# Last layer's rows loaded by groups, sending merged into the experts' stage, second bias moved from TensorE to DVE

### Which function is being tuned?

```
def _L1_gnn_ref(...):
    ...
    for l in range(n_layers):
        agg = jax.ops.segment_sum(h[src], dst, num_segments=n) / deg
        h = jax.nn.relu(agg @ W_agg[l] + h @ W_self[l] + b_hid[l])
    return h @ W_out + b_out

def _L1_ffn_ref(h, gate_w, gate_b, w1, b1, w2, b2):
    ...
    C = max(1, math.ceil(CAPACITY_FACTOR * T / E))
    ...
    buf = jnp.zeros((E, C, D), dtype=h.dtype).at[idx, pos_safe].set(x, mode='drop')
    hmid = jax.nn.relu(jnp.einsum('ecd,edf->ecf', buf, w1) + b1[:, None, :])
    ybuf = jnp.einsum('ecf,efd->ecd', hmid, w2) + b2[:, None, :]
    ...
...
x = x + _L1_gnn_ref(_layernorm(x, axis=-1), ...)
x = x + _L1_ffn_ref(_layernorm(x, axis=-1)[None], ...)[0]
```

### What was edited?

- `fetch` is gone. Inside the "go" stage SP loads `H` in seven DMAs, one a group, behind the weight and the bias (`feed`); DVE waits for a group's own semaphore before it fills that group's first tile. "go" is now written out group by group, without a hardware loop (`straight=True`).
- `moe1_send` is gone as a stage. Its 49 indirect DMAs are the first thing that POOL does in `moe1`. SP loads the biases and both experts' weights of the first pair at the start of the stage, then waits for `sent`, then loads the rows of both. `hid` lies on the memory of `xn`.
- The second bias is loaded on all partitions (1024 KB), PE's ninth call for a tile is gone, and DVE's copy to `y` is an addition of that bias.

```
+            for i in range(NG):
+                ts = slice(G * i, G * i + G)
+                sp.dma_start(g.H[:, ts, :], tiles_of(g.hout)[:, ts, :]).then_inc(group_in[i], 16)
...
         def fill(dve, dst, t):
+            if t % G == 0:
+                dve.wait_ge(group_in[t // G], 16)
...
+                  straight=True, feed=feed)
...
-def moe1_send(g, xn, put):
...
-def moe1(g):
+def moe1(g, xn, put):
...
-        hid = sb("hid", [P, FC, SLOTS])
+        hid = xn[:, 0:FC * SLOTS // D, :].rearrange("p t d -> p (t d)").rearrange("p (f c) -> p f c", f=FC)
...
-        b1, b2 = sb("b1", [P, NE, FC]), sb("b2", [1, NE, D])
+        b1, b2 = sb("b1", [P, NE, FC]), sb("b2", [P, NE, D])
...
+            def weights(e, e2):
+                for dst, src in ((w1[:, e2], w1v), (w2[:, e2], w2v)):
+                    sp.dma_start(dst, src[:, bass.ds(e, 1)].rearrange("p a k c -> p (a k) c")).then_inc(loaded[e2], 16)
...
-                if not first:
-                    sp.wait_ge(out_done, (e - 1) * ST)
+                if first:
+                    if e2 == 0:
+                        weights(0, 0)
+                        weights(1, 1)
+                        sp.wait_ge(sent, 16 * NT)
+                    sp.dma_start(rows[:, e2], slots[:, e]).then_inc(loaded[e2], 16)
+                    return
+                sp.wait_ge(out_done, (e - 1) * ST)
...
+            for t in range(NT):
+                n = P if t < NT - 1 else LAST
+                pool.indirect_dma_start(g.slots, bass.IndirectOffsetOnAxis(put[0:n, t:t + 1], 0),
+                                        xn[0:n, t, :], None).then_inc(sent, 16)
...
-                        nc.tensor.matmul(ps[0:n, 4 + st % 4, 0:D], hid[:, k, st * P:st * P + n], w2[:, e2, k, :],
-                                         start=k == 0, stop=False)
-                    nc.tensor.matmul(ps[0:n, 4 + st % 4, 0:D], g.ones[0:1, 0:n], tile_b2(e), start=False,
-                                     stop=True).then_inc(out_done, 1)
+                        ins = nc.tensor.matmul(ps[0:n, 4 + st % 4, 0:D], hid[:, k, st * P:st * P + n], w2[:, e2, k, :],
+                                               start=k == 0, stop=k == FC - 1)
+                    ins.then_inc(out_done, 1)
...
-                    dve.tensor_copy(y[0:n, e2, st, :], ps[0:n, 4 + st % 4, 0:D]).then_inc(out_kept, 1)
+                    dve.tensor_tensor(y[0:n, e2, st, :], ps[0:n, 4 + st % 4, 0:D], tile_b2(e, n), ALU.add).then_inc(out_kept, 1)
...
+            dve.wait_ge(small, 32)
...
-                fetch(g)
...
-                    moe1_send(g, xn, put)
-                moe1(g)
+                    moe1(g, xn, put)
```

More of the change, by code:

```diff
@@ L508, in __init__ @@
                  finish=None, finisher="act", store=None, links=0, setup_dve=None, keep=None, extra=(),
-                 stores_turned=False, xt=None, width=P, w=None, last=None, only=None, beside=None, straight=False):
+                 stores_turned=False, xt=None, width=P, w=None, last=None, only=None, beside=None, straight=False, feed=None):
         nc = g.nc
@@ L550, in _ @@
                     sp.dma_start(dst, src).then_inc(loaded, 16)
+                if feed:
+                    feed(sp)
                 if store:
@@ L2468, in gnn_out, with feed @@
         bias = s.enter_context(g.nc.sbuf_tensor("go_bias", [P, D], F32))
+        group_in = [s.semaphore(f"go_group_in{i}") for i in range(NG)]
+        def feed(sp):
+            for i in range(NG):
+                ts = slice(G * i, G * i + G)
+                sp.dma_start(g.H[:, ts, :], tiles_of(g.hout)[:, ts, :]).then_inc(group_in[i], 16)
         def fill(dve, dst, t):
+            if t % G == 0:
+                dve.wait_ge(group_in[t // G], 16)
             dve.tensor_tensor(tile_at(g.X, t), tile_at(g.X, t), bias[:, :], ALU.add)
@@ L2477, in gnn_out @@
         NodeStage(g, "go", s, KD, D, [(0, KD, g.inp["L1_gnn_W_out"])], None, fill=fill, finish=finish,
-                  finisher="dve", extra=[(bias[:, :], every_partition(g.inp["L1_gnn_b_out"]))])
+                  finisher="dve", extra=[(bias[:, :], every_partition(g.inp["L1_gnn_b_out"]))],
+                  straight=True, feed=feed)
 def moe1_rows(g, xn, logits):
@@ L2599, in moe1 @@
         xt = sb("xt", [P, KD, SLOTS])
-        hid = sb("hid", [P, FC, SLOTS])
+        hid = xn[:, 0:FC * SLOTS // D, :].rearrange("p t d -> p (t d)").rearrange("p (f c) -> p f c", f=FC)
         y = sb("y", [P, 2, ST, D])
-        b1, b2 = sb("b1", [P, NE, FC]), sb("b2", [1, NE, D])
+        b1, b2 = sb("b1", [P, NE, FC]), sb("b2", [P, NE, D])
+        sent, = sems(nc, s, "n1", "sent")
         ps = s.enter_context(nc.psum_tensor("n1_ps", [P, 8, 512], F32))
@@ L2607, in moe1, with tile_b2 @@
         rows_of = lambda st: P if st < ST - 1 else CAP - (ST - 1) * P
-        def tile_b2(e):
-            return b2[:, bass.ds(e, 1), :].rearrange("p a c -> p (a c)")
+        def tile_b2(e, n):
+            return b2[0:n, bass.ds(e, 1), :].rearrange("p a c -> p (a c)")
         def pairs(engine, body):
@@ L2621, in _ @@
             sp.dma_start(b1[:, :, :], g.inp["L1_ffn_b1"].rearrange("e (k p) -> p e k", p=P)).then_inc(small, 16)
-            sp.dma_start(b2[:, :, :], g.inp["L1_ffn_b2"].rearrange("(a e) d -> a e d", a=1)).then_inc(small, 16)
+            sp.dma_start(b2[:, :, :], g.inp["L1_ffn_b2"].rearrange("(a e) d -> a e d", a=1).broadcast_to([P, NE, D])).then_inc(small, 16)
             w1v = g.inp["L1_ffn_w1"].rearrange("e (k p) c -> p e k c", p=P)
             w2v = g.inp["L1_ffn_w2"].rearrange("e (k p) c -> p e k c", p=P)
+            def weights(e, e2):
+                for dst, src in ((w1[:, e2], w1v), (w2[:, e2], w2v)):
+                    sp.dma_start(dst, src[:, bass.ds(e, 1)].rearrange("p a k c -> p (a k) c")).then_inc(loaded[e2], 16)
             def body(i, e2, first):
                 e = 2 * i + e2
-                if not first:
-                    sp.wait_ge(out_done, (e - 1) * ST)
+                if first:
[6 more added lines that the diff above has]
+                sp.wait_ge(out_done, (e - 1) * ST)
                 for dst, src in ((rows[:, e2], slots), (w1[:, e2], w1v), (w2[:, e2], w2v)):
```

### What did one profiled run look like?

How to read it: one execution, slowest core, us unless ns; L and a number is a source line. 1 busy time by engine, 2 the same in 40 slices (tenths; PEclk the granted TensorE clock), 3 DMA queues, 4 the chain that set the end, 5 groups by cost and what they waited for, 6 DMA issues and landing times. The chain is left out here.

```text
span 5881.4 us, 69602 instructions
## 1 busy us (share of the span) xinstructions
PE 4185.6 (71%) x18152; PEld 3096.4 (53%) x18152; DVE 2758.6 (47%) x7297; ACT 1982.0 (34%) x5006; POOL 2240.3 (38%) x2356
## 2 busy tenths in 40 slices
PE   3567667677723059972319999999999995739992
PEld 2344444444413048861117777777768884616551
DVE  5777777788776121114317777433333332600104
ACT  0355545555522013320016666333333332201112
POOL 0276656666667767767760000100011000030004
PEclk9766766766665559986759999999999998769996
DMA  2344464443320237752113333533353333021213
GB/s 74 108 137 122 122 207 122 122 122 105 79 75 0 73 113 215 213 168 81 32 26 95 100 100 102 181 102 102 102 167 110 96 96 100 3 87 58 86 36 94
DMA packets 622335, 608.11 MB, mean 103 GB/s; under 512 B 151624, under 2 KB 545385, under 8 KB 621955
## 3 DMA queue, kind: packets, MB, share of 16 engines
q1 hardware_dynamic: 504540, 336.87, 19.2%
q0 software_dynamic: 110320, 259.57, 15.2%
q10 hardware_dynamic: 7096, 7.33, 0.4%
HBM read 432.93 MB, written 171.37 MB: 103 GB/s over the span
## 5 line engine op out<-in xcount | busy, mean ns | idle before, releaser
L1972 PE MATMUL gl_ps<-hp,gl_wide 128*128 128x512 f32 x7203 | 1737.1, 399 | 222.6 <-ACT gl_wide L2031 216.2
L1972 PEld LDWEIGHTS gl_ps<-hp,gl_wide 128*128 128x128 f32 x7203 | 1346.7, 188 | 555.8 <-ACT gl_wide L2031 220.3
L2031 ACT CAST gl_wide<-gl_adj 128x512 fp32r<-128x512 uint8 (+2 forms) x1274 | 757.5, 596 | 998.4 <-PE gl_ps L1972 707.9
L1332 POOL DMA_INDIRECT adj<-value,place x832 | 853.6, 1026 | 334.1 <-issue 267.3
L2031 DVE CAST gl_wide<-gl_adj 128x512 fp32r<-128x512 uint8 (+2 forms) x637 | 262.0, 412 | 724.8 <-PE gl_ps L1972 665.8
L1073 PE MATMUL gs_ps<-X,gs_ohf 128*128 128x260 f32 x896 | 425.7, 598 | 179.2 <-DVE X L1184 125.1
L958 POOL DMA_INDIRECT X<-gtable,gs_idx x448 | 442.2, 987 | 240.3 <-issue 124.4
L1934 POOL DMA_DIRECT2D parts<-gl_parts x98 | 57.1, 583 | 1225.8 <-DVE gl_parts L2111 1215.2
L958 POOL DMA_INDIRECT gs_rows<-gtable,gs_idx x432 | 430.7, 997 | 235.0 <-issue 120.5
L1073 PE MATMUL gs_ps<-gs_rows,gs_ohf 128*128 128x260 f32 x864 | 401.1, 587 | 163.5 <-DVE gs_rows L1184 112.9
L2077 DVE TENSOR_TENSOR gl_cs<-gl_cs,gl_adj 128x512 f32<-128x512 f32 (+2 forms) x624 | 411.6, 660 | 61.3 <-DMA gl_adj<-adj 5.3
(11 more groups left out here) (386 smaller groups left out, 5773.8 us busy)
## 6 DMA issues: line engine op xcount, KB each, us to landing
gl_adj<-adj SPq DMA_DIRECT2D x1617, 64.0 KB, 1.9
m_w<-in_L_ffn_W SPq DMA_DIRECT2D x114, 512.0 KB, 5.1
adj<-gs_zero SPq DMA_DIRECT2D x49, 784.0 KB
parts<-gl_parts POOLq DMA_DIRECT2D x98, 384.0 KB, 3.0
hp<-parts POOLq DMA_DIRECT2D x14, 1792.0 KB
gl_own<-parts POOLq DMA_DIRECT2D x147, 128.0 KB, 3.5
n_w<-in_L_ffn_w SPq DMA_DIRECT2D x16, 1024.0 KB, 12.6
slots<-gs_zero SPq DMA_DIRECT2D x3, 4864.0 KB, 21.9
```

Source lines behind the costliest of these rows:

```text
L1332: pool.indirect_dma_start(entries, bass.IndirectOffsetOnAxis(g.place[:, c:c + 1].bitcast(U32), 0), g.value[:, c:c + 1], None).then_inc(g.c ...
L1972: ins = nc.tensor.matmul(ps[:, bank(n, u), :], wide[:, (NT * n + j) % WR, u * P:(u + 1) * P], hp[:, j, :], start=j == 0, stop=j == NT - 1)
L2031: copy(wide[:, t % WR, 0:cols], adj[:, t % AR, 0:cols]).then_inc(done, 1)
```

### How long did it take before?

| | us |
|---|---|
| median of 3 runs | 5882.95 (5880.68 to 5884.29) |
| the profiled execution | 5882.97 |
| its span, first to last instruction | 5881.4 |
| `fetch` issues its DMA | 4977.4 into the span |
| first DVE work of "go" | 5002.4 |
| first send | 5154.6 |
| first PE work of `moe1` | 5243.4 |
| first gather of `moe1_add` | 5773.5 |

### Did it help?

Faster: a run takes 1.5% less time than it did.

The changed kernel takes **5796.31 us** (median of 4 runs, 5793.96 to 5799.24) against 5882.35 (4 runs, 5880.68 to 5884.29) for the kernel before on the same chip: a ratio of 0.9854, interval 0.9837 to 0.9871. The prediction was 5795.7 with a range of 5788 to 5816, so it holds. Two errors of opposite sign lie inside it, though, and the stages show them. The profiled execution took 5793.96 us, 89.0 less than that of before (5882.97).

The account below looks back on a forecast made before the run. Bounds were a serial wait for the last layer's rows, a gap before the experts, and PE in the experts. Terms 18.8 + 16.5 + 52 = 87.3 off 5882.97 gave 5795.7 us, range 5788 to 5816.

Parts of the forecast that it names:

- Rows by groups: Start of "go": DVE begins after one group's load instead of all rows, at 4983.6 instead of 5002.4; 18.8 us saved.
- rival C: Load of `H`: seven loads share the engines and land together, so the first term is gone; 5814 us, chance 0.05.
- DVE so begins at 4977.4 + 3.6 + 2.6: Start of "go": weight's issue, 3.6 us to DVE's start, 2.6 us for one group, giving 4983.6.
- Sends beside weights: Before the experts: PE begins near 5226.9 instead of 5243.4, with weights loaded during the sends; 16.5 us saved.
- rival B: Sends in the experts' stage: they fall behind the weights, end 16 us later, second term gone; 5812 us, chance 0.08.
- 21.7 us "from the sends' end": Gap before the experts: claimed time from the sends' end to PE's first work, where only the rows' load must stand.
- The drain, the barrier, the biases and both weights are all off that path: Path to PE's first expert turn: these are covered by 62 us of sends, within the term of 16.5 us.
- The bias call: Experts: without PE's ninth call a tile takes 3.46 us instead of 4.27, 0.81 less over 64 tiles; 52 us saved.
- Rival A: Experts: only the bias call's own time goes, 28 us, and breaks at tile changes stay; 5820 us, chance 0.05.
- Rival D: Experts: TensorE stays at 1.2 GHz; 5900 us if the first pair runs at that level, chance 0.04.

Follow-up runs that it names:

- the other two executions: The changed kernel run twice more, unchanged, each against the kernel before: 5804.80 us (ratio 0.9867) and 5796.05 us (ratio 0.986).
- part one alone: Kernel before with only the last layer's rows loaded by groups inside "go", written out without the load's own stage: 5871.53 us, ratio 0.9977.
- the single load: Changed kernel with its seven loads of `H` made one inside "go", weight and bias still beside it: 5817.12 us, ratio 0.9897.
- Part two alone: Kernel before with only the sends moved into the experts' stage beside the weights, PE's ninth call kept: 5871.94 us, ratio 0.9982.
- the drain behind the sends: Changed kernel with one drain of POOL added right behind the 49 sends: 5796.10 us, ratio 0.9856.
- again: The changed kernel unchanged, run once more on another comparison's chip against the kernel before: 5804.80 us, ratio 0.9867.

### Why was the prediction right, and where it was not?

- **Rows by groups: predicted 18.8, measured 17.8** (17.4 and 17.9 in the other two executions, 17.4 in part one alone). The mechanism is the one described, and rival C is refuted by the first fill and by the single load, which is 16.9 us later. The size was off by the first load: the step "DVE so begins at 4977.4 + 3.6 + 2.6" put DVE 6.2 us behind the weight's issue, and it was 7.2 to 7.6. A seventh of the long load's time was too little for the first of seven.
- **Sends beside weights: predicted 16.5, measured 16.0 at the place, 12.0 in all.** The sends kept 1.28 us, their weights had long landed, and SP waited for the last send; rival B is refuted. The rows landed within 5.7 us of their issue where 5.3 were estimated. (The prediction's 21.7 us "from the sends' end" begin where POOL sees them landed; from the end of the last send itself to PE's first turn it was 25.95 us before and is 9.91 after.) **The step that failed is the sentence "The drain, the barrier, the biases and both weights are all off that path".** It is true of the path to PE's first turn, but the term counts all that left that path as saved. For barrier, biases and weights that holds. The drain joined another path, the end of the experts' stage, 4.0 us longer. Part two alone shows the same 4722 ns, and the drain behind the sends takes them away.
- **The bias call: predicted 52, measured 50.8 to 53.0** in the changed kernel, 53.4 alone. Rival A (28) is refuted by the rows of 128 products without a break. The Trainium skill, "TensorE: Matmul & The Clock Gate", section "Why this matters for your kernels", counts a product over few rows as long as one over 128. No run here has a call of one row by itself. Between calls of 128 rows a call of one row cost 0.80 us a tile, and the same call over 128 rows 0.44, two times the usual 0.216; so here the two do not cost the same, and the measurement decides. DVE's addition at 425 ns cost nothing, as said.
- **Rival D** did not occur: the clock rose within the first expert as before (0.93 over it, 0.94 before) and was granted at 1.00 in the next, 5262.60 to 5321.00.
- **The sum.** 87.3 predicted, 80.1, 80.6 and 78.8 measured. From the stages alone the time would be near 5803, inside the range. That the median came within 0.6 us of the prediction is luck: the profiled one of the first runs began the stretch 8.9 us early, which made up for the terms that were too large. In two further comparisons the gain of the medians was 79.6 (5884.39 - 5804.80) and 84.5 (5880.51 - 5796.05). The rival that the early start belongs to the change is not borne out: the same kernel began the stretch at 4968.5, 4979.5 and 4970.4, and kernels with other parts of the change between 4968.2 and 4979.2. Whether some small part of it is the change's cannot be said from so few executions.

### What carries over to other kernels?

When a stage is merged into the next one, follow each thing that its end did, not only its barrier: a cost that stands at a stage's end may be owed for the work, and be asked for at the next end, on a path that was free of it. A transfer that everything waits for is worth cutting where its first consumer needs only a piece; to drop a barrier and load something ahead of it gave 0.9 us here, the cutting 16.9. And read a kernel's gain off the stages that the change touches, in more than one execution, before trusting that a total which fits confirms the terms.

### What was not expected of the hardware?

**POOL's drain grows with the DMAs that POOL issued since the last one, up to some 100 of them.** 49 sends: 4.07 us; 49 sends and 8 stores: 4.72; 8 stores: 0.71; and at the end of the first mixture's sends, 98 of them, in the trace of before:

```profile
L102 POOLq DRAIN  x1: 8057/8057/8057, 2079.8 to 2079.8; - x1
```

That is 0.082 to 0.089 us a DMA each time, and the 487 us from the last send's end to the drain in the changed kernel (5678.4 - 5191.5) took nothing off it. Larger numbers do not follow this. In the same trace a stage with 232 indirect DMAs ends with the first of these drains, and the graph layers, with 314 loads and stores by POOL, with the second:

```profile
L102 POOLq DRAIN  x1: 812/812/812, 3055.4 to 3055.4; - x1
...
L102 POOLq DRAIN  x1: 8377/8377/8377, 4942.3 to 4942.3; - x1
```

What a drain costs behind more than 98 DMAs is left open here.

**The stage "nr" has two lengths, by 2.8 us.** From its first issue to the first send nothing is changed in any of the kernels; yet it took 95.0 to 95.7 us in eight of the twelve profiled executions and 97.8 to 98.1 in four. PE's timeline in "nr", the last group's products, of the changed kernel and of part one alone; behind each the row of the table of stretches for them:

```profile
5106.90 3.32 PE L666 MATMUL nr_ps<-nr_w,nr_xt 128*128 128x8 f32 x28
```

```profile
5106.90:5110.30 3.40, 3.32 (x29) 3.23 (x28) 1.04 (x7) 0.56 (x2) 0.00 (x0) 0.96 0.00 0
```

```profile
5113.94 5.98 PE L666 MATMUL nr_ps<-nr_w,nr_xt 128*128 128x8 f32 x28
```

```profile
5113.00:5120.00 7.00, 6.92 (x34) 6.82 (x32) 1.05 (x7) 1.39 (x4) 0.00 (x0) 0.50 0.00 0
```

In the eight the last group took 3.2 to 3.7 us, in the four 5.98: in the two shown TensorE was granted 2.4 GHz nearly throughout (0.96) in the one and 1.2 (0.50) in the other. Earlier groups are mixed in both, and the next group's turns start 10.8 to 11.2 us after the last group's either way; only the last group stands on the path. Part one drew the long form, and looked 2.9 us worse for it.

**The scatter ahead of the stretch is old.** PE's first product of the second network's layers, in two executions of the changed kernel (first profile, and again):

```profile
3054.14 45.27 PE L1974 MATMUL gl_ps<-hp,gl_wide 128*128 128x512 f32 x188 [206.97 <-ACT gl_wide L2033]
```

```profile
3064.34 45.57 PE L1974 MATMUL gl_ps<-hp,gl_wide 128*128 128x512 f32 x188 [211.34 <-ACT gl_wide L2033]
```

10.2 of the 11.1 us between them at 4970 are there by 3060, 1900 us ahead of the first instruction that the change touches. What causes them earlier was not looked into.
